# Spreading a token maximum by a stride-zero transpose, new step orders on the engines, and the first-half shift of the logits on VectorE in a ViT tower with soft mixture of experts

**Profile.** How to read it: one execution, slowest core, us unless ns; L and a number is a source line. 1 busy time by engine, 2 the same in 40 slices (tenths; PEclk the granted TensorE clock), 3 DMA queues, 4 the chain that set the end, 5 groups by cost and what they waited for, 6 DMA issues and landing times.

```text
span 476.9 us, 10110 instructions; the slowest of 8 cores (472.1 to 476.9 us)
## 1 busy us (share of the span) xinstructions
PE 456.3 (96%) x3914; PEld 421.9 (88%) x3914; DVE 336.3 (71%) x883; ACT 234.3 (49%) x584; POOL 94.6 (20%) x110
## 2 busy tenths in 40 slices
PE   8899999999999999999989979899999999999996
PEld 7798889888888898988968779799999999999996
DVE  3696989898889888888944648766587587435211
ACT  1364686667767767678682534343333333343000
POOL 1330115233152132510510041211102102000000
PEclk9999999999999999999988979999999999999999
DMA  8610002705414051120395429999999999941111
GB/s 207 211 48 2 1 1 78 208 18 147 124 48 140 1 142 46 35 102 1 112 272 167 151 64 303 346 300 278 316 314 299 335 320 271 260 109 48 29 41 33
DMA packets 20647, 70.69 MB, mean 148 GB/s; under 512 B 2456, under 2 KB 13576, under 8 KB 16376
## 3 DMA queue, kind: packets, MB, share of 16 engines
q1 hardware_dynamic: 19352, 68.83, 48.0%
q10 hardware_dynamic: 1248, 1.22, 1.0%
HBM read 51.34 MB, written 6.08 MB: 120 GB/s over the span
## 4 chain that ended last, share of the span: by engine, by line
PE 80%; DVE 11%; ACT 3%; issue 3%; DMA 2%; SPq 0%; POOL 0%; DVEq 0%; ACTq 0%
PE ps L1338 12%; PE ps L1306 10%; PE ps L1432 9%; PE ps L834 9%; PE ps L417 5%; PE ps L1319 5%; PE ps L505 4%; PE ps L541 4%; PE ps L457 3%; PE ps L808 3%; PE ps L766 3%; DVE xn L628 2%; PE ps L1288 2%; PE ps L526 2%; DMA posb<-in_pos 2%
## 5 line engine op out<-in xcount | busy, mean ns | idle before, releaser
L1350 ACT ACTIVATE hid<-ps,b1T 128x128 f32<-128x128 f32 x192 | 53.0, 375 | 85.8 <-PE ps L1338 47.5
L583 ACT ACTIVATE S<-S,mn 99x99 f32<-99x99 f32 x192 | 61.8, 408 | 8.9 <-DVE mn L679 8.9
L1338 PE MATMUL ps<-wbuf,hid 128*128 128x192 f32 x384 | 65.2, 326 | 0.0
L1338 PEld LDWEIGHTS ps<-wbuf,hid 128*128 128x128 f32 x384 | 62.0, 190 | 0.2 <-ACT hid L1350 0.2
L1387 DVE TENSOR_SCALAR xs<-ps,gT,bT 128x128 f32<-128x128 f32 x96 | 32.1, 403 | 37.0 <-PE ps L1288 37.0
L1151 POOL TENSOR_TENSOR Td<-LT,tok_bc 128x396 f32<-128x396 f32 x32 | 36.0, 1153 | 80.6 <-ACT tok_bc L854 80.6
L1306 PE MATMUL ps<-xs,wbuf 128*128 128x128 f32 x384 | 51.0, 284 | 0.0
L834 PE MATMUL ps<-xn,E 99*128 99x193 f32 x256 | 49.0, 336 | 0.3 <-ACT E L868 0.2
L1306 PEld LDWEIGHTS ps<-xs,wbuf 128*128 128x128 f32 x384 | 47.4, 196 | 2.0
L834 PEld LDWEIGHTS ps<-xn,E 99*128 99x128 f32 x256 | 43.0, 194 | 1.6 <-ACT E L868 1.2
L890 ACT ACTIVATE xs<-ps,rz 128x192 f32<-128x192 f32 x64 | 23.3, 415 | 31.9 <-DVE rz L963 31.9
(11 more groups left out here) (131 smaller groups left out, 835.8 us busy)
## 6 DMA issues: line engine op xcount, KB each, us to landing
wbuf<-in_w SPq DMA_DIRECT2D x32, 1152.0 KB, 10.5
ein<-xs SPq DMA_DIRECT2D x32, 192.0 KB, 2.6
combine_scratch<-Td SPq DMA_DIRECT2D x6, 792.0 KB, 6.4
ein<-ys SPq DMA_DIRECT2D x24, 193.0 KB, 10.5
wbuf<-in_xT SPq DMA_DIRECT2D x7, 594.0 KB, 8.4
wbuf<-combine_scratch SPq DMA_DIRECT2D x4, 792.0 KB, 13.7
LT<-combine_scratch SPq DMA_DIRECT2D x2, 792.0 KB, 13.0
cys<-ys SPq DMA_DIRECT2D x8, 193.0 KB, 8.9
```

The source lines that it names most:

```text
L583: p = act.activation(s, s, ACT.Exp, bias=mn[:, t, n:n + 1], scale=-1.0)
L1338: mm = pe.matmul(ps[:, out_bank(p), u * EMB:(u + 1) * EMB], hid[p % 2][:, u, c, :], ew2[p % NW][:, u, c, :], start=(c == 0), stop=(c == HC ...
L1350: g = act.activation(hid[p % 2][:, u, m, :], ps[:, hidden_bank(p, u), m * 128:(m + 1) * 128], ACT.Gelu, bias=b1T[:, m, 2 * p + u:2 * p + u ...
```

**Starting point.**

| | before |
|---|---|
| median of 3 runs | 479.64 us (479.2 to 481.42) |
| the profiled execution, its own time | 478.74 us |
| its span on the slowest core | 476.9 us (cores: 472.1 to 476.9) |
| TensorE busy in the span | 456.3 us (96%) |
| VectorE busy | 336.3 us (71%) |
| ScalarE busy | 234.3 us (49%) |
| GpSimd busy | 94.6 us (20%) |
| chain of work that ended last: TensorE, VectorE, ScalarE | 80%, 11%, 3% |
| VectorE shift of two slot groups (L910), mean | 563 ns |
| GpSimd shift of four slot groups (L1163), mean | 1572 ns |

**Reference program.**

```python
h = tokens(x) + pos_embed                     # 198 tokens x 192 features an image
h = h + attention(layernorm(h))               # 12 heads, causal
h = h + ffn(layernorm(h))

def ffn(x, phi, ln_g, ln_b, w1, b1, w2, b2):  # 64 experts, 16 slots each: 1024 slots
    phi_n = phi * rsqrt(sum(phi ** 2, axis=0) + EPS_NORM)
    logits = einsum("bmd,npd->bmnp", x, phi_n)
    D = softmax(logits, axis=1)                       # over the tokens (dispatch)
    C = softmax(logits.reshape(b, m, n * p), axis=-1) # over the slots (combine)
    Xs = einsum("bmd,bmnp->bnpd", x, D)
    ...                                               # layernorm, w1, gelu, w2 of each expert
    return einsum("bsd,bms->bmd", Ys, C)
```

**Modification.** The token maximum is spread by a transpose whose input is `tok_max` read with stride zero along the free axis (99 x 128, one value a row); the diagonal matrix and the ones are gone, with the two VectorE operations that built the diagonal. The shift of the first four slot groups is a VectorE step (`m.shift0`) and no longer a GpSimd one. The order lists are new; among others the dispatch step x3 of the image before stands first on TensorE, `a.proj` stands behind `m.x2`, and `e.norm1` ahead of `m.slot0` on VectorE.

```diff
@@ -243,8 +241,7 @@
             pool.memset(minus_half[:, :], -0.5).then_inc(pool_set, 1)
             pool.memset(eps_ln[:, :], EPS).then_inc(pool_set, 1)
             pool.memset(mask[:, :], 0.0).then_inc(pool_set, 1)
-            pool.memset(ones[:, :], 1.0).then_inc(pool_set, 1)
-            pool.wait_ge(pool_set, 5)
+            pool.wait_ge(pool_set, 4)
             pool.affine_select(out=ident[:, :], in_=ident[:, :], compare_op=ALU.not_equal, fill=1.0,
                                base=0, pattern=[[-1, 128]], channel_multiplier=1).then_inc(ident_set, 1)
             for c in (0, 2):
@@ -345,12 +342,10 @@
         tpart_ready = sem("tpart_ready")
         tpartT_ready = sem("tpartT_ready")
         tmax_ready = sem("tmax_ready")
-        tdiag_ready = sem("tdiag_ready")
         tbc_ready = sem("tbc_ready")
         tbc_copied = sem("tbc_copied")
         U_ready = sem("U_ready")
         CT_ready = sem("CT_ready")
-        Td_first_ready = sem("Td_first_ready")
         Td_ready = sem("Td_ready")
         TdT_ready = sem("TdT_ready")
         E_ready = sem("E_ready")
@@ -789,17 +784,17 @@
             @staticmethod
             def tokmax_spread(pe, i):
 
-                pe.wait_ge(tdiag_ready, i + 1)
+
+                pe.wait_ge(tmax_ready, i + 1)
                 for t in range(2):
-                    mm = pe.matmul(ps[:, tokmax_bank(i), 256 + t * TT:256 + (t + 1) * TT], ones[:, :], tok_diag[:, t, :],
-                                   start=True, stop=True)
+                    mm = pe.transpose(ps[:, tokmax_bank(i), 256 + t * TT:256 + (t + 1) * TT],
+                                      tok_max[:, t:t + 1].broadcast_to([TT, 128]), ident[0:TT, 0:TT])
                 mm.then_inc(tbc_ready, 1)
 
             @staticmethod
             def shifted_turn(pe, i, embedded):
 
-                pe.wait_ge(Td_first_ready, i + 1)
-                pe.wait_ge(Td_ready, 2 * (i + 1))
+                pe.wait_ge(Td_ready, 3 * (i + 1))
                 pe.wait_ge(LT_copied, (i + 1) * 4)
 
                 pe.wait_ge(qk_spread, embedded)
@@ -947,13 +942,9 @@
             def tokmax(dve, i):
 
                 dve.wait_ge(tpartT_ready, i + 1)
+                wait_past(dve, tbc_ready, i)
                 dve.tensor_reduce(tok_max[:, :], ps[0:TT, tokmax_bank(i), 0:256].rearrange("p (t n) -> p t n", t=2), AX.X,
                                   ALU.max).then_inc(tmax_ready, 1)
-                dve.wait_ge(tmax_ready, i + 1)
-                for t in range(2):
-                    d = dve.tensor_scalar(tok_diag[:, t, :], ident[0:TT, 0:TT], tok_max[:, t:t + 1], None,
-                                          ALU.mult)
-                d.then_inc(tdiag_ready, 1)
 
             @staticmethod
             def dispatch(dve, i, k):
@@ -965,31 +956,32 @@
 
 
 
-        PE_ORDER = ["a.s0", "a.v", "n.x3", "a.s1", "e.embed0", "e.embed1", "m.turn2", "a.s2", "m.l0", "a.p0", "m.l2",
+        PE_ORDER = ["n.x3", "a.s0", "a.v", "a.s1", "e.embed0", "e.embed1", "m.turn2", "a.s2", "m.l0", "a.p0", "m.l2",
                     "e.turn1", "a.p1", "e.q0", "e.q1", "e.q2", "a.w0", "m.dturn", "a.p2", "m.tokmax", "m.x0", "a.w1",
-                    "m.spread", "m.x1", "a.proj", "m.x2"]
-        ACT_ORDER = ["a.s0", "m.turn2", "a.s1", "m.l1", "m.l0", "a.p0", "m.l2", "m.l3", "e.turn1", "a.p1", "a.s2",
-                     "m.dturn", "a.p2", "e.qk", "m.spread", "m.x0", "m.x1", "m.combine", "m.x2", "e.v", "m.x3"]
-        DVE_ORDER = ["a.s0", "n.x3", "m.norm2", "a.s1", "e.embed", "a.s2", "m.slot0", "e.norm1", "m.slot1", "m.slot2",
-                     "m.shift1", "m.shift2", "e.spread0", "e.spread1", "m.tokpart", "a.weigh0", "m.tokmax",
-                     "a.weigh1", "m.x0", "e.k", "m.x1", "a.proj", "m.x2"]
+                    "m.spread", "m.x1", "m.x2", "a.proj"]
+        ACT_ORDER = ["a.s0", "m.turn2", "a.s1", "m.l0", "m.l1", "a.p0", "m.l2", "m.l3", "e.turn1", "a.p1", "a.s2",
+                     "m.dturn", "a.p2", "e.qk", "m.x0", "m.spread", "m.x1", "m.x2", "m.combine", "e.v", "m.x3"]
+        DVE_ORDER = ["a.s0", "n.x3", "m.norm2", "a.s1", "e.embed", "a.s2", "e.norm1", "m.slot0", "m.shift0",
+                     "m.slot1", "m.shift1", "m.slot2", "m.shift2", "e.spread0", "e.spread1", "m.tokpart", "a.weigh0",
+                     "m.x0", "m.tokmax", "a.weigh1", "m.x1", "e.k", "m.x2", "a.proj"]
+        POOL_ORDER = ["e.rstd", "m.combine", "e.hb", "a.rstd"]
         PE_EARLY = ["e.turn1", "e.q0", "e.q1", "e.q2"]
         ACT_EARLY = ["e.turn1", "e.squares", "e.qk"]
         DVE_EARLY = ["e.embed", "e.norm1", "e.spread0", "e.spread1", "e.squares", "e.k"]
         PE_FIRST = ["e.embed0", "e.embed1", "a.s0", "a.v", "a.s1", "a.s2", "a.p0", "e.turn1", "a.p1", "e.q0", "e.q1",
-                    "e.q2", "a.w0", "a.p2", "a.w1", "a.proj"]
-        ACT_FIRST = ["a.s0", "a.s1", "a.p0", "a.v", "e.turn1", "a.p1", "a.s2", "e.qk", "a.p2", "e.v"]
-        DVE_FIRST = ["e.embed", "a.s0", "a.s1", "a.s2", "e.norm1", "e.phi", "e.spread0", "e.spread1", "a.weigh0",
+                    "a.w0", "e.q2", "a.p2", "a.w1", "a.proj"]
+        ACT_FIRST = ["a.s0", "a.v", "a.s1", "a.p0", "e.turn1", "a.p1", "a.s2", "a.p2", "e.qk", "e.v"]
+        DVE_FIRST = ["e.embed", "a.s0", "a.s1", "a.s2", "e.norm1", "e.phi", "e.spread0", "a.weigh0", "e.spread1",
                      "a.weigh1", "e.k", "a.proj"]
         PE_LAST = ["a.s0", "a.v", "n.x3", "a.s1", "m.turn2", "a.s2", "m.l0", "a.p0", "m.l2", "a.p1", "a.p2", "a.w0",
                    "m.dturn", "a.w1", "m.x0", "a.proj", "m.x1", "m.x2", "m.x3", "z.turn2", "z.l0", "z.l2", "z.d0",
-                   "m.tokmax", "z.d1", "z.x0", "z.d2", "m.spread", "z.d3", "z.x1", "z.x2"]
-        ACT_LAST = ["a.s0", "m.turn2", "a.s1", "m.l1", "m.l0", "a.p0", "a.s2", "m.l2", "a.p1", "m.l3", "a.p2",
-                    "m.dturn", "m.x0", "m.x1", "m.x2", "z.turn2", "m.x3", "z.l0", "z.l1", "z.d0", "z.l2", "z.d1",
-                    "z.l3", "z.x0", "m.spread", "z.d2", "z.d3", "z.x1", "z.x2", "z.x3"]
-        DVE_LAST = ["a.s0", "n.x3", "m.norm2", "a.s1", "a.s2", "m.slot0", "m.slot1", "m.slot2", "m.shift2",
-                    "m.shift1", "a.weigh0", "a.weigh1", "m.x0", "a.proj", "m.x1", "z.norm2", "m.x2", "m.x3",
-                    "m.tokpart", "z.c0", "z.c1", "m.tokmax", "z.c2", "z.x0", "z.c3", "z.x1"]
+                   "z.x0", "m.tokmax", "z.d1", "m.spread", "z.x1", "z.d2", "z.x2", "z.d3"]
+        ACT_LAST = ["a.s0", "m.turn2", "a.s1", "m.l1", "m.l0", "a.p0", "a.s2", "a.p1", "m.l2", "m.l3", "a.p2",
+                    "m.dturn", "m.x0", "m.x1", "m.x2", "z.turn2", "m.x3", "z.l0", "z.l1", "z.l2", "z.d0", "z.l3",
+                    "z.x0", "z.d1", "m.spread", "z.d2", "z.x1", "z.d3", "z.x2", "z.x3"]
+        DVE_LAST = ["a.s0", "n.x3", "m.norm2", "a.s1", "a.s2", "m.slot0", "m.shift0", "m.slot1", "m.slot2",
+                    "m.shift1", "m.shift2", "a.weigh0", "a.weigh1", "m.x0", "a.proj", "m.x1", "z.norm2", "m.x2",
+                    "m.x3", "m.tokpart", "z.c0", "z.c1", "z.c2", "z.x0", "m.tokmax", "z.c3", "z.x1"]
 
         FILLED = {"m.turn2": 2, "a.s2": 3, "m.l0": 5}
 
@@ -1134,7 +1126,7 @@
                     dve_moe.tokmax(dve, i - 1)
                 elif s in ("m.c0", "m.c1", "m.c2", "m.c3"):
                     dve_moe.last_shift(dve, int(s[3]))
-                elif s in ("m.shift1", "m.shift2"):
+                elif s in ("m.shift0", "m.shift1", "m.shift2"):
                     dve_moe.shift(dve, i - 1, int(s[7]))
                 elif s[:3] == "m.x":
                     dve_moe.dispatch(dve, i - 1, int(s[3]))
@@ -1153,34 +1145,25 @@
                                         ALU.subtract)
             u_.then_inc(U_ready, 1)
 
-        def pool_shift(pool, i):
-
-
-            js = SLOT_PARTS[0]
-            pool.wait_ge(smax_ready, 3 * i + 1)
-            wait_past(pool, TdT_ready, 2 * (i - 1))
-            wait_past(pool, CT_stored[i % 2], i // 2 * 16)
-            pool.tensor_tensor(Td(i)[:, js, :], LT(i)[:, js, :],
-                               slot_max[:, js].unsqueeze(2).broadcast_to([128, js.stop - js.start, TOK]),
-                               ALU.subtract).then_inc(Td_first_ready, 1)
-
-        def run_pool(pool, i, parts):
-            if "e" in parts:
-                pool_rstd(pool, i + 1, mv1, ve1, rs1, mv1_ready, ve1_ready, rs1_ready, xn1_ready)
-            if "m" in parts:
-                pool_shift(pool, i - 1)
-                if i < LAST:
-                    pool_combine(pool, i - 1)
-            if "e" in parts:
-
-                if i == -1:
-                    pool.wait_ge(bproj_loaded, 16)
-                wait_past(pool, h2_ready, i + 1)
-                pool.tensor_tensor(hb[:, :, :], h[:, :, :],
-                                   bproj[0:TT, :].unsqueeze(1).broadcast_to([TT, 2, EMB]),
-                                   ALU.add).then_inc(hb_ready, 1)
-            if "a" in parts:
-                pool_rstd(pool, i, mv2, ve2, rs2, mv2_ready, ve2_ready, rs2_ready, xn2_ready)
```

(21 more changed lines are left out.)

**Effect.** The kernel now needs 0.54% less time.

| | before | after |
|---|---|---|
| median of 11 runs each | 479.61 us (476.66 to 482.27) | 477.26 us (475.47 to 479.85) |
| ratio of the times, 95% interval | | 0.9946 (0.9925 to 0.9967) |
| span of the slowest core in the profiled execution | 476.9 us | 475.5 us |
| TensorE busy in that span | 456.3 us | 453.5 us |
| GpSimd busy in that span | 94.6 us | 83.7 us |

The changed kernel is faster by 0.5%, 2.6 us by the ratio, with 1.6 to 3.6 us inside the interval. In some executions of these kernels the cores of a die show a lower granted clock and take some per cent longer; all times, ratios and core spans here leave those executions out.

The account below looks back on a forecast made before the run. TensorE was taken to bound the middle turns, busy 29.48 of 30 us. From 479.6 us, 3.6 us (0.6 us in each of six middle turns) and 0.4 us (last turn) came off: 475.6 us, range 472.3 to 479.0 us.

Parts of the forecast that it names:

- TensorE bounds the middle turns: Middle turns: TensorE, busy 29.48 of 30 us, sets the pace; net 0.6 us off each of six, 3.6 us.
- The normalising step collided with GpSimd: Middle turns: moving the shift to VectorE, behind the normalising step, ends the 1.2 us collision and TensorE's 0.34 us wait.
- The shorter spread: Token maximum's spread on TensorE in each turn: 0.38 us instead of 0.69 us, 0.3 us less a turn.
- a small gain at the projection: Middle turns: the projection, placed behind x2, should hide its small wait for VectorE; no size of its own given.
- The second scores: Middle turns: with x3 gone from between first and second scores, TensorE may wait 0.1 to 0.2 us for masked scores.
- The last turn: Last turn, where TensorE waits 2.76 us for the first expert inputs: little gain expected, 0.4 us off.
- The expert phase: Expert phase, TensorE's own work: no gain expected.

**Why the prediction was right on the time and half right on the reasons.**

**The main cause.** The change makes the kernel 0.5% faster (479.6 to 477.3 us; ratio 0.9946, 0.9925 to 0.9967) because each middle turn of TensorE, which has no room, falls from 30.80 to 30.25 us. Of these 0.55 us, 0.33 us come from VectorE's normalising step, which now stands ahead of the slot maximum and no longer collides with GpSimd's shift, and 0.22 us from the stride-zero spread and the new step orders together (30.47 to 30.25). Either of these two by itself makes the turn longer: the spread by 0.13 us (30.80 to 30.93), the orders by 0.56 us (30.47 to 31.03).

| kernel | middle turn |
|---|---|
| before | 30.80 us |
| stride-zero spread alone | 30.93 us |
| shift on VectorE and the normalising step ahead of the slot maximum, alone | 30.47 us |
| both, all other orders old | 30.60 us |
| both, new orders (the change) | 30.25 us |
| the change with the old spread | 31.03 us |
| the change with the shift back on GpSimd | 30.25 us |

**TensorE bounds the middle turns.** Right. The prediction took 0.6 us a turn off, and it was 0.55 us; over six middle turns, at equal places in the order, 3.5 us against the 3.6 us forecast. The time of 475.6 us was forecast with a range of 472.3 to 479.0 us, and the measured 477.3 us lies in it, though the gain is 2.4 us where 4.0 us were forecast. The missing 1.6 us are not in the middle turns but in the last turn and in how far the slowest core stands behind the others, below.

**The normalising step collided with GpSimd.** Right in size, and right that the cure works, but half of the cure was not needed. The step takes 0.66 us where it took 1.85 us, and TensorE's wait of 0.34 us for it is gone; the run with this part alone saved 0.33 us a turn. But the prediction counted on the shift's move to VectorE together with the place of the step. In the changed kernel with the shift put back on GpSimd, and the normalising step left ahead of the slot maximum, the turn was 30.25 us all the same. The place of one step in VectorE's list is enough, and the move is worth nothing in the middle turns. It costs nothing either: VectorE's 0.98 us of shift take the place of the 1.19 us that the collision cost (1.85 - 0.66). No run has the step's new place alone in the otherwise old kernel, and none has the move without the new place, so whether the move alone would also have removed the wait is not shown.

The step is two `tensor_scalar`. Before the change the first took 0.37 us, and the second, which began 0.13 us behind the start of GpSimd's shift (1.57 us from 151.94), took 1.56 us:

```profile
152.07 1.56 DVE L628 TENSOR_SCALAR xn<-h,mv,rs 99x192 f32<-99x192 f32 x1
```

The Trainium skill, SBUF — State Buffer, section "Who interferes with whom", says that a `tensor_scalar` can take the port pair that VectorE and GpSimd share, and that whichever engine begins first holds it for its whole instruction while the other is blocked. By that rule the second `tensor_scalar` waits for the end of GpSimd's instruction, and the trace agrees: it ended at 153.63 us, 0.12 us behind GpSimd's shift.

**The shorter spread was booked as 0.3 us of TensorE's time a turn.** This step failed as it was put. TensorE does spend 0.38 us there and not 0.69. But in the kernel with the new spread alone the projection, one dispatch step on, waits for VectorE, and the time from the start of the spread to the projection stayed 1.89 us, as before; the saving became a longer wait. It even cost 0.13 us a turn: VectorE's split of q then began 0.08 us behind one of GpSimd's combine shifts and no longer 0.22 us ahead of it, took 1.51 us where it had taken 0.89 us, and the residual sum and the first scores behind it came late. TensorE keeps the saving when the new order puts two dispatch steps between the spread and the projection, and a third between the projection and the first scores. No run moved the projection alone, so which of the moved steps is needed is read from the rows and not shown by a run. In the changed kernel, here on core 2, the projection starts on time:

```profile
132.35 0.38 PE L790 MATMUL ps<-ident,tok_max 99*128 99x99 f32 x2
132.57 2.81 PE L829 MATMUL ps<-xn,E 99*128 99x193 f32 x16
...
133.81 0.36 DVE L701 TENSOR_TENSOR onT<-ps,turned 128x198 f32<-128x198 f32 x1
...
135.22 2.11 PE L536 MATMUL ps<-wproj,onT 128*99 128x192 f32 x12
```

`onT` is there at 134.17, a microsecond before the projection. The spread and the orders need each other. With the new orders and the old spread the turn was 31.03 us, since TensorE waits 0.43 us for the diagonal; VectorE's token maximum and diagonal now stand behind a reciprocal that waits 0.62 us for a dispatch step of TensorE. The new orders are worth 0.35 us a turn with the new spread (30.60 to 30.25), where the prediction had given them about nothing, a small gain at the projection against a small loss at the second scores. That the sizes of the spread and of the orders missed and the sum did not is luck: -0.33 for the normalising step, +0.13 for the spread in its old surroundings and -0.35 for the orders make the same -0.55 that was forecast from other parts.

**The second scores would wait 0.1 to 0.2 us.** Right in kind, and a little larger than booked. Without a dispatch step between the first and second scores, the second scores begin 1.63 us after the start of the v projection; the step behind the v projection began 1.39 us after it before, so 0.24 us are new. The waits of the changed kernel in five middle turns, on its slowest core (total, times, longest):

```profile
PEld ps L486 <- DVE S L668: 2.0, 5, 0.4
...
PEld ps L790 <- DVE tok_max L946: 0.9, 5, 0.2
```

**The last turn was booked as 0.4 us off.** Wrong: at equal places it is about 1.2 us longer. The prediction looked only at the wait for the first expert input, which did fall (2.76 to 1.89 us), and missed what comes ahead of it. At the start of the last turn there is no dispatch step of an older image behind the projection any more, so the first scores wait for the residual sum:

```profile
228.53 2.11 PE L536 MATMUL ps<-wproj,onT 128*99 128x192 f32 x12
231.39 0.30 PE L486 MATMUL ps<-k_high,qT 32*99 32x100 f32 x4 [0.74 <-DVE h_all L710]
```

And from the last turn of the normalised rows to the first expert input it is 17.05 us and not 16.3, with three new waits for exponentials (1.77 us together). With the three lists of the last turn put back that was 16.3 us again, but the stretch ahead of it was 0.38 us longer, and the whole time could not be told from that of the change (0.9955 against 0.9946). VectorE, which reaches the first expert's statistics earlier in the new order, then waits for the transfer of the rows:

```profile
275.09 1.14 DVE L1342 BATCH_NORM_STATS2 est<-ein 128x6 f32<-128x192 f32 x4 [1.05 <-DMA ein<-xs]
```

That statistics step begins 3.35 us behind the issue of the transfer it waits for (271.74 us); with the old lists of the last turn it began 2.66 us behind, without a wait. With the shift back on GpSimd and the new lists the same stretch was 16.5 us on four cores and 17.2 us or more on the others, so the lists alone do not decide it. Why the transfer lands sooner or later was not found.

**The expert phase was booked as unchanged.** It is 0.78 us shorter on the cores with the common value. The token maximum of the last image is spread there, and the wait of 0.64 us for its diagonal fell to 0.15 us and the spread by 0.3 us. With the spread alone changed this stretch was 191.68 us too, against 192.48 before.

**What the whole time adds.** By the stretches the change is worth 3.1 us, and the median fell by 2.35 us (1.6 to 3.6 us by the ratio's interval). The spans of all cores in all executions show what happens between the two. The median core took 471.0 us in the 11 executions of the change, against 474.6 us in 29 executions of the kernel before on one chip and 474.4 us in 9 on another: a typical core gains 3.4 to 3.6 us. But the slowest core, which is the time, stood 4.4 us above its execution's median core in the change and 3.0 and 3.2 us before, so about 1 us of the gain is given back. This goes with the spread. Where the kernels differ in the spread alone, the distance is 4.2 us against 3.0 us (in the kernel before), 4.6 us against 2.9 us (with the shift and the normalising step also changed) and 4.4 us against 2.3 us (in the change). All five kernels with the new spread together have 4.3 us over 45 executions, and the three with the old one 2.9 us over 53, with a standard error of 0.3 us on the difference.

In the profiled executions cores lose time near 400 us. Of the change five of eight cores waited 0.7 to 2.1 us there, and before only one did, for 0.46 us. On core 0, where outputs of the experts left late:

```profile
391.07 0.56 DVE L1381 COPY ys<-ps 128x384 f32<-128x384 f32 x1 [2.82 <-DMA ein<-ys]
...
394.91 2.00 DVE L1370 TENSOR_SCALAR xs<-ps,gT,bT 128x128 f32<-128x128 f32 x6
...
396.06 2.60 PE L1289 MATMUL ps<-xs,wbuf 128*128 128x128 f32 x12 [1.90 <-issue]
```

Behind that wait the granted clock of the core was also down, at a mean of 0.57 from 396 to 400 us, near the lower level. An earlier start of the experts does not explain it: the kernel with the new spread alone, whose turns are longer than before, waited 3.1 and 3.8 us there on two cores. By what path the spread of the last image, near 300 us, would make transfers near 400 us late was not found.

**What to carry to other kernels.**

On an engine without room, a shorter instruction is worth its saving only if the next step that waits for another engine is also reached with slack: look from the instruction onward to the first wait, and see whether its releaser moves. When two engines collide, look first whether the order of the steps takes the short, wanted one out of the other's way; moving the work may be needless. Orders and the cost of a step belong together: a step that is late on one engine (the diagonal) rules out an order that is otherwise the better one.

**What the runs showed of the hardware.**

- A transpose of a 99 x 128 view with stride zero along its free axis (two of them) took 0.38 us, the same as two transposes of 128 x 99 dense data; two fp32 matmuls of the same output took 0.69 us, with four instructions where the transposes have two.
- Which of two engines begins first decides which one is delayed, and 0.3 us of start time turned it round. VectorE's `scalar_tensor_tensor` of two 128 x 594 inputs took 0.89 us when it began 0.22 us ahead of a GpSimd `tensor_tensor`, and GpSimd's instruction then took 1.48 us; begun 0.08 us behind it, it took 1.51 us and GpSimd's 0.96 us. That agrees with the Trainium skill, SBUF — State Buffer, section "Who interferes with whom": issue order decides who blocks, and an instruction of VectorE with two inputs in SBUF contends with a GpSimd instruction that reads SBUF.
- Steps that repeat are exact: in every kernel all middle turns of all eight cores lay within 0.02 us of their common value, while the whole time moved by 4 to 7 us from execution to execution. A change of 0.1 us a turn can be read from one trace and not from the medians.
